# Reordering GpSimd's step, the input loads and the start of an attention and expert-FFN kernel

### What does this kernel compute?

```python
# x, ctx: (64, 64, 128); 16 heads of depth 8; 8 experts, capacity 512 of 4096 tokens
x = x + xattn(value=ctx, key=ctx, query=layernorm(x), mask)      # 64 keys per batch row
z = layernorm(x)
probs = softmax(z @ gate)                                        # 4096 x 8
scores, token_idx = top_k(probs.T, k=512)                        # 512 tokens per expert
h = gelu(einsum("ecd,edh->ech", z[token_idx], W1) + b1)
routed = zeros.at[token_idx].add((h @ W2 + b2) * scores)
x = x + routed + (gelu(z @ Ws1 + bs1) @ Ws2 + bs2)
```

### What does the change do?

GpSimd's xh1 moves from the middle of its step to the front, ahead of the two softmax products, and the chunks of the inverse deviation are cut finer and taken at other steps. The first unit's x is normalised by VectorE. The loads of X after the first go to ScalarE's DMA queue. The bias columns come ready from the host in place of a load of rows, a transposition and a copy. TensorE does the second probability product ahead of the masks, and the one product with a bias column moves behind the first transposes.

```diff
-XCH = ((0, 2), (2, 8), (8, 16), (16, NT))
+XCH = ((0, 2), (2, 8), (8, 16), (16, 24), (24, NT))
@@ SyncE
-            sp.dma_start(X[:, XCH[1][0]:XCH[1][1], :], x_v[:, XCH[1][0]:XCH[1][1], :]).then_inc(x_ld[1], 16)
             sp.dma_start(cin[:, 1], ctx_v[:, UT:2 * UT, :]).then_inc(ctx_ld[1], 16)
...
-            for k in (2, 3):
-                sp.dma_start(X[:, XCH[k][0]:XCH[k][1], :], x_v[:, XCH[k][0]:XCH[k][1], :]).then_inc(x_ld[k], 16)
@@ ScalarE
-            act.dma_start(bias_rows[:], biases).then_inc(q["br_ld"], 16)
+            act.dma_start(bias_c[:], biases).then_inc(q["br_ld"], 16)
+            for k in range(1, len(XCH)):
+                act.dma_start(X[:, XCH[k][0]:XCH[k][1], :], x_v[:, XCH[k][0]:XCH[k][1], :]).then_inc(x_ld[k], 16)
...
-            act.wait_ge(q["pe_bias"], 1)
-            nc.scalar.copy(bias_c[:], psJ[:, 0:NR]).then_inc(q["bias_ok"], 1)
-            act.wait_ge(q["bo2_mm"], 1)
-            act.wait_ge(q["bias_ok"], 1)
-            nc.scalar.activation(bo2[:], psJ[:, 0:1], ACT.Identity, bias=bias_c[:, R_BO:R_BO + 1]).then_inc(q["bo2_ok"], 1)
...
+                    if not s.looped and s.u0 == FIRST:
+                        act.wait_ge(q["bo2_mm"], 1)
+                        nc.scalar.activation(bo2[:], psO[:, 0:1], ACT.Identity, bias=bias_c[:, R_BO:R_BO + 1]).then_inc(q["bo2_ok"], 1)
@@ GpSimd, the step
             def body(s):
+                if s.on(3):
+
+                    wait(pool, "t_xt", s.u(2))
+                    xhat_1(s.u(3), s.par(3))
+                if not s.looped:
+                    for n, k in ((-1, 2), (2, 3)):
+                        if s.u0 == n:
+                            spread_1(k)
                 if s.on(0):
                     normalise(s, 0)
...
-                if not s.looped:
-                    for n, k in ((FIRST, 1), (0, 2), (3, 3)):
-                        if s.u0 == n:
-                            spread_1(k)
-                if s.on(3):
-
-                    wait(pool, "t_xt", s.u(2))
-                    xhat_1(s.u(3), s.par(3))
-                if s.on(-2):
                     wait(pool, "t_x2t", s.u(-3))
...
+                if not s.looped and s.u0 == 3:
+                    spread_1(4)
 
             pool.wait_ge(q["cpool"], 4)
-            pool.wait_ge(x_ld[0], 16)
-            spread_1(0)
-            xhat_1(0, 0)
+            pool.wait_ge(q["v_ve0"], 1)
+            nc.gpsimd.tensor_tensor(rs1[:, 0:UT], ve1[:, 0:UT], mhalf[:, 0:UT], ALU.pow).then_inc(q["pl_rs1"], 1)
+            spread_1(1)
             pipeline(pool, body)
@@ VectorE
-                if not s.looped and 0 <= s.u0 < 3:
-                    if s.u0 == 0:
-                        dve.wait_ge(x_ld[3], 16)
-                    stats_1((16, 21, 26)[s.u0], (21, 26, NT)[s.u0])
+                if not s.looped and 0 <= s.u0 < 4:
+                    dve.wait_ge(x_ld[3 + s.u0 // 2], 16)
+                    stats_1(16 + 4 * s.u0, 20 + 4 * s.u0)
...
             stats_1(*XCH[0])
+            dve.wait_ge(q["v_ag1"], UT)
+            nc.vector.tensor_scalar(ve1[:, 0:UT], mv1[:, 0:UT, 1], EPS, None, ALU.add).then_inc(q["v_ve0"], 1)
+            dve.wait_ge(q["pl_rs1"], 1)
+            for t in range(UT):
+                nc.vector.tensor_scalar(xh1[:, 0, t], X[:, t, :], mv1[:, t, 0:1], rs1[:, t:t + 1], ALU.subtract, ALU.mult).then_inc(q["v_xh0"], 1)
             tables_1()
@@ TensorE
-            pe.wait_ge(q["br_ld"], 16)
-            tr(psJ[:, 0:NR], bias_rows[:], ident[0:NR, 0:NR]).then_inc(q["pe_bias"], 1)
-            pe.wait_ge(q["bias_ok"], 1)
             pe.wait_ge(q["w_ld"], 16)
-            mm(psJ[:, 0:1], wo, bias_c[:, R_BV:R_BV + 1], start=True, stop=True).then_inc(q["bo2_mm"], 1)
-            pe.wait_ge(q["bo2_ok"], 1)
...
                     ins.then_inc(q["t_xt"], 1)
+                    if not s.looped and s.u0 == FIRST:
+                        pe.wait_ge(q["br_ld"], 16)
+                        mm(psO[:, 0:1], wo, bias_c[:, R_BV:R_BV + 1], start=True, stop=True).then_inc(q["bo2_mm"], 1)
...
                 if s.on(-1):
                     p_v(s, 0)
+                if s.on(-1):
+                    p_v(s, 1)
                 if s.on(1) and (s.looped or s.u0 >= 0):
                     masks(s)
-                if s.on(-1):
-                    p_v(s, 1)
```

More of the change, by code:

```diff
@@ L91, in build @@
         ident = cst[:, C_ID:C_ID + P]
-        bias_rows = sb("bias_rows", [NR, P])
         bias_c = sb("bias_c", [P, NR])
@@ L185, in build @@
         psJ = es.enter_context(nc.psum_tensor("psJ", [P, 512], F32))
-        names = """c_ld ct_ld act_tab br_ld w_ld m_ld kb_ld wf_ld x_ld0 x_ld1 x_ld2 x_ld3 ctx_ld0 ctx_ld1 tab_st0 tab_st1
+        names = """c_ld ct_ld act_tab br_ld w_ld m_ld kb_ld wf_ld x_ld0 x_ld1 x_ld2 x_ld3 x_ld4 ctx_ld0 ctx_ld1 tab_st0 tab_st1
             kbd_ld0 kbd_ld1 mst_ld0 mst_ld1 x2_st0 x2_st1
-            pe_bias bias_ok bo2_mm bo2_ok cdve cpool mrow mzero
-            v_st1 v_ag1 pl_ve1 pl_rs1 pl_c1 pl_xh1 v_max v_sub v_sum v_rec a_o pl_pn v_x1 v_st2 v_ag2 pl_ve2 pl_rs2 pl_c2 pl_xh2
+            bo2_mm bo2_ok cdve cpool mrow mzero
+            v_st1 v_ag1 v_ve0 v_xh0 pl_ve1 pl_rs1 pl_c1 pl_xh1 v_max v_sub v_sum v_rec a_o pl_pn v_x1 v_st2 v_ag2 pl_ve2 pl_rs2 pl_c2 pl_xh2
             v_gate a_xt a_k a_q a_v a_exp a_pt a_y a_x2t
@@ L197, in build @@
         q = {n: sem(n) for n in names}
-        x_ld = [q[f"x_ld{k}"] for k in range(4)]
+        x_ld = [q[f"x_ld{k}"] for k in range(len(XCH))]
         ctx_ld = [q["ctx_ld0"], q["ctx_ld1"]]
@@ L471, in spread_1 @@
                 nc.gpsimd.tensor_scalar(ve1[:, c0:c1], mv1[:, c0:c1, 1], EPS, None, ALU.add).then_inc(q["pl_ve1"], 1)
-                pool.wait_ge(q["pl_ve1"], k + 1)
+                pool.wait_ge(q["pl_ve1"], k)
                 nc.gpsimd.tensor_tensor(rs1[:, c0:c1], ve1[:, c0:c1], mhalf[:, c0:c1], ALU.pow).then_inc(q["pl_rs1"], 1)
@@ L479, in xhat_1 @@
                 nc.gpsimd.tensor_tensor(xh1[:, par], x1, mv1[:, bass.ds(UT * u, UT), 0:1].to_broadcast([P, UT, D]), ALU.subtract).then_inc(q["pl_c1"], 1)
-                wait(pool, "pl_c1", u + 1)
+                wait(pool, "pl_c1", u)
                 nc.gpsimd.tensor_tensor(xh1[:, par], xh1[:, par], rs1[:, bass.ds(UT * u, UT)].unsqueeze(2).to_broadcast([P, UT, D]), ALU.mult).then_inc(q["pl_xh1"], 1)
             def body(s):
+                if s.on(3):
[5 more added lines that the diff above has]
+                            spread_1(k)
                 if s.on(0):
@@ L934, in body @@
                     wait(pe, "a_v", s.u(1))
-                    wait(pe, "pl_xh1", s.u(3))
+                    if not s.looped and s.u0 == FIRST:
+                        pe.wait_ge(q["v_xh0"], UT)
+                    wait(pe, "pl_xh1", s.u(2))
                     wait(pe, ctx_ld[s.par(2)], 16 * (s.half(2) + 1))
@@ L1115 @@
               "W1": a["L0_ffn_W1"], "W2": a["L0_ffn_W2"], "Ws1": a["L0_ffn_Ws1"], "Ws2": a["L0_ffn_Ws2"],
-              "weights": np.concatenate(small, axis=1), "biases": np.concatenate([r.reshape(-1, P) for r in rows]),
+              "weights": np.concatenate(small, axis=1), "biases": np.ascontiguousarray(np.concatenate([r.reshape(-1, P) for r in rows]).T),
               "consts": consts, "kbits": kbits}
```

### What did one profiled run look like?

How to read it: one execution, slowest core, us unless ns; L and a number is a source line. 1 busy time by engine, 2 the same in 40 slices (tenths; PEclk the granted TensorE clock), 3 DMA queues, 4 the chain that set the end, 5 groups by cost and what they waited for, 6 DMA issues and landing times.

```text
span 404.1 us, 8399 instructions
## 1 busy us (share of the span) xinstructions
PE 297.1 (74%) x3050; PEld 181.2 (45%) x3050; DVE 213.4 (53%) x595; ACT 186.0 (46%) x312; POOL 219.9 (54%) x216
## 2 busy tenths in 40 slices
PE   3464878678888888888688888988699999693000
PEld 2244656565666556666553333443454454341000
DVE  3376898578888788889616888796000000000000
ACT  2053656466666667666656344433424544240000
POOL 5315466556666666666731111118647888766662
PEclk9997989699999999999999999998769999997555
DMA  6612111011111111111029900000312333332331
GB/s 203 168 34 67 32 31 57 15 58 57 55 42 55 55 51 47 54 41 32 28 66 297 199 26 27 26 28 12 83 37 56 40 42 48 46 27 26 27 31 14
DMA packets 39836, 23.61 MB, mean 58 GB/s; under 512 B 10063, under 2 KB 37376, under 8 KB 39808
## 3 DMA queue, kind: packets, MB, share of 16 engines
q1 hardware_dynamic: 32888, 17.87, 15.5%
q0 software_dynamic: 5632, 4.33, 8.2%
q10 hardware_dynamic: 1288, 1.04, 0.9%
HBM read 12.09 MB, written 6.42 MB: 46 GB/s over the span
## 4 chain that ended last, share of the span: by engine, by line
POOL 27%; PE 26%; issue 23%; DVE 10%; DMA 5%; ACT 5%; SPq 2%; POOLq 0%; ACTq 0%; DVEq 0%
POOL out L554 11%; POOL Pn L531 7%; PE psS L874 5%; DVE junk L696 4%; DMA out<-yo,idx 3%; POOL Pn L465 3%; PE psO L885 3%; PE psT L838 2%; ACT Pn L388 2%; PE psS L826 2%; PE psO L851 2%; PE psJ L1042 2%; DVE sums L619 2%; PE psJ L994 2%; POOL rs L494 2%
## 5 line engine op out<-in xcount | busy, mean ns | idle before, releaser
L465 POOL TENSOR_TENSOR Pn<-Pn,rsum 128x1024 f32<-128x1024 f32 x32 | 60.8, 1902 | 73.4 <-DVE rsum L622 73.3
L361 ACT ACTIVATE hT<-psS,bias_c 128x512 f32<-128x512 f32 x64 | 46.8, 731 | 66.5 <-PE psS L874 66.3
L554 POOL DMA_INDIRECT out<-yo,idx x32 | 50.0, 1564 | 18.5 <-DMA out<-yo,idx 10.0
L619 DVE TENSOR_REDUCE sums<-Pn 128x16 f32<-128x1024 f32 x32 | 38.8, 1214 | 27.0 <-ACT Pn L388 26.6
L531 POOL DMA_INDIRECT Pn<-gather_table,idx x32 | 36.6, 1144 | 20.1 <-DVE idx L773 11.1
L794 DVE TENSOR_TENSOR yo<-psT,Pn 128x512 f32<-128x512 f32 x8 | 5.5, 692 | 76.7 <-DMA out<-yo,idx 51.9
L605 DVE TENSOR_REDUCE mx<-psS 128x16 f32<-128x1024 f32 x32 | 39.0, 1217 | 8.3 <-PE psS L826 8.3
L838 PE MATMUL psT<-cst,Pn 128*128 128x128 f32 x256 | 39.2, 292 | 2.4 <-POOL Pn L465 1.7
L383 ACT COPY PTs<-psT 128x512 f32<-128x512 f32 x64 | 36.0, 592 | 10.5 <-PE psT L838 10.5
L611 DVE TENSOR_TENSOR Pn<-psS,mx 128x1024 f32<-128x1024 f32 x32 | 39.2, 1225 | 2.7
L522 POOL TENSOR_TENSOR yo<-yo,X 128x512 f32<-128x512 f32 x8 | 10.1, 1265 | 52.7 <-ACT yo L377 52.7
(11 more groups left out here) (131 smaller groups left out, 487.3 us busy)
## 6 DMA issues: line engine op xcount, KB each, us to landing
Kbd<-KT SPq DMA_DIRECT2D x64, 32.0 KB, 1.8
gather_table<-xh SPq DMA_DIRECT2D x16, 128.0 KB, 1.9
X2T<-x2Ts SPq DMA_DIRECT2D x16, 128.0 KB, 2.1
w<-W SPq DMA_DIRECT2D x1, 2048.0 KB, 9.0
w<-W SPq DMA_DIRECT2D x8, 256.0 KB, 6.8
out<-yo SPq DMA_DIRECT2D x8, 256.0 KB, 2.3
cin<-ctx SPq DMA_DIRECT2D x15, 128.0 KB, 2.2
X<-x SPq DMA_DIRECT2D x1, 512.0 KB, 4.1
```

The source lines that it names most:

```text
L361: nc.scalar.activation(hT[:, m], psS[:, m], ACT.Gelu_apprx_tanh, bias=bias_c[:, b:b + 1]).then_inc(q["a_h"], 1)
L465: nc.gpsimd.tensor_tensor(pn, pn, rsum[:, pr].unsqueeze(2).to_broadcast([P, H, S]), ALU.mult).then_inc(q["pl_pn"], 1)
L554: pool.indirect_dma_start(out=out_rows, out_offset=bass.IndirectOffsetOnAxis(ap=idx[:, e, i:i + 1], axis=0), in_=yo[:, e % 2, i, :], in_of ...
L619: nc.vector.tensor_reduce(sums[:, pr], Pn[:, s.par(0), pr].rearrange("p (h k) -> p h k", k=S), AX.X, ALU.add).then_inc(q["v_sum"], 1)
```

### How long did it take before?

| | |
|---|---|
| Median of three runs | 407.36 us |
| Profiled execution: its time / its span | 405.94 / 404.1 us |
| PE busy | 297.1 us (74%) |
| DVE busy | 213.4 us (53%) |
| ACT busy | 186.0 us (46%) |
| POOL busy | 219.9 us (54%) |
| Chain that ended last: POOL / PE / issue / DVE | 27% / 26% / 23% / 10% |

### Did it help?

Faster: a run takes 6.6% less time than it did.

The changed kernel takes 381.72 us (median of four runs, 377.72 to 383.28) against 407.49 us before in the same comparison: a ratio of 0.9342, 95% interval 0.9251 to 0.9434. The profiled execution took 382.22 us with a span of 380.4 us. Ratios use executions in the chip's fast state alone; of those reported here only one, the 386.25 us of the last experiment, was in the slow one.

A forecast was written before the change was run, and what follows sets the result against it. No engine was full before; with xh1 moved first, VectorE was to bind the attention pipeline's settled step. Savings of 9 + 8 + 3 = 20 us off 407.4 gave 387.5, said as 388 us, range 380 to 398.

The forecast's parts named there:

- the main mechanism: Attention pipeline: xh1 first in GpSimd's step is ready a step ahead, its loop opens and VectorE binds; about 1.1 us a step.
- the sum of 20 us: Whole kernel: 9 us from eight settled steps, 8 us from the first five and 3 us at the start, off 407.4.
- The settled step: Eight steps of the attention pipeline: from 10.73 to 9.6 us each, VectorE binding, about 9 us less in all.
- The first five steps: Pipeline from 25.20 to 86.62 us: rsqrt chunks leave the chain, 12.3 to about 10.7 us a step, 8 us less.
- The start: Before the first scores: X loads on another queue and bias transposes off TensorE's start, 3 us less, not the whole gap.
- TensorE's new order: TensorE's second probability product ahead of the masks: counted as zero.
- The way to a slower time that was feared: Early loads delay the first keys and a busier TensorE gets less clock: about 412 us; slower by over 1% 0.02.

The follow-up runs named there:

- the last experiment: The changed kernel with TensorE's old order, the masks between the two probability products: 381.73 us (377.87 to 386.25), ratio 0.9279.
- The four variants: Changed kernel with xh1 behind the products (402.02 us), X loads on SyncE (380.39), or TensorE's old order (381.73); kernel before with GpSimd's new step alone (381.22).

### Why was the prediction right?

The forecast was 388 us with a range of 380 to 398; the kernel took 381.72 us against 407.49 before. The direction, the main mechanism and the range held; the sum of 20 us was 5.8 us short of the measured 25.8, with two terms too small and one that did not come.

**The main cause is the place of one pair of GpSimd operations, the normalisation of x for the unit three steps on (xh1).** Behind the two softmax products it closed a loop: products, xh1, TensorE's transposes, ScalarE's copy, the exponential, VectorE's row sums, products. In front of the products it runs while GpSimd waits for VectorE anyway (28.4 us of such waits over eight settled steps before, 14.8 us after) and is ready over 5 us before TensorE wants it. With everything else of the change kept and xh1 alone put back, the kernel took 402.02 us, the settled step (from one unit's row sums to the next, once all chunks are done) went back from 9.10 to 10.79 us, the value of before, and TensorE again stood 1.70 us before its transposes. With GpSimd's new step alone in the kernel before, it took 381.22 us, as little as the whole change (409.36 us before in that comparison). So GpSimd's step, with the chunks and VectorE's statistics that go with it, is all of the measured gain; with xh1 late, the rest of the change was worth 7.3 us (402.02 against 409.36).

**The settled step: right, and sized too small.** It was forecast that VectorE, freed of its wait for the exponential, would bind the step at about 9.5 us, taken as 9.6, for 9 us in eight steps. The step is 9.10 us and the eight steps gave 13.5 us. The step that failed is the single row from which the wait was read and its rounding down: 1.21 us there, taken as 1.1. Over the eight steps VectorE waited 10.5 us for the exponential, 1.0 us for scores and 0.7 us before a small copy, 1.5 us a step in all; of these 12.2 us, 1.1 us are left. Another 2.1 us is VectorE's busy time, 68.43 of 72.80 us now and 70.49 of 86.30 before. With 1.1 us of waits left VectorE binds, as was forecast, but TensorE is as full, busy 69.46 us with 3.2 us of waits.

**The first five steps: right in direction, and sized too small.** 8 us were forecast, from the chunks of inverse deviations (one of 2.93 us) leaving the chain. The five steps went from 61.91 to 49.06 us, 12.85 us less; with xh1 alone put back they took 52.70 us, so 3.6 us of it is again xh1. What the sum left out is TensorE's clock. Three times before, TensorE waited for an xh1, twice with a chunk ahead of it, and then did the next rows at about half pace; the rows at 48.05 us show the pace without that. The first two brackets name no releaser, but the xh1 were done at 36.16 and 58.46 us, just ahead:

```profile
36.26 0.66 PE L938 MATMUL psJ<-cst,xh 128*128 128x128 f32 x2 [4.60 <-issue]
...
37.14 1.91 PE L838 MATMUL psT<-cst,Pn 128*128 128x128 f32 x8
...
48.05 0.41 PE L938 MATMUL psJ<-cst,xh 128*128 128x128 f32 x2 [1.46 <-issue]
...
48.52 1.04 PE L838 MATMUL psT<-cst,Pn 128*128 128x128 f32 x8
...
58.56 0.66 PE L938 MATMUL psJ<-cst,xh 128*128 128x128 f32 x2 [2.64 <-issue]
...
59.44 1.92 PE L838 MATMUL psT<-cst,Pn 128*128 128x128 f32 x8
...
73.83 0.69 PE L938 MATMUL psJ<-cst,xh 128*128 128x128 f32 x2 [5.07 <-POOL xh L481]
...
74.74 1.92 PE L838 MATMUL psT<-cst,Pn 128*128 128x128 f32 x8
```

The granted clock was 0.50 from 36 to 40 us, 0.76 from 60 to 64 and 0.52 from 72 to 76 (0.50 is the lower of its two levels, 1.2 GHz, and 1.00 the upper, 2.4 GHz). The same five groups of rows took 2.80 us at full pace (48.05 to 50.85) and 5.26, 4.27 and 5.17 us in these stretches, so the lower clock cost about 6 us there, an estimate from these rows. In the changed kernel TensorE has no wait over 1.7 us from 30 us to the end of the five steps, and its granted clock stays at 1.00. So part of what looked like the price of the chunks was the price of the slow rows behind TensorE's waits.

**The start: wrong.** 3 us were forecast from moving the X loads out of SyncE's queue and the bias transposition out of TensorE's start. The first scores came at 18.18 us, no sooner than the 17.63 us before (another execution with the old start had 17.98). Two steps of the forecast failed. It took the scores to wait for the keys alone: before, TensorE's mask products, which stand ahead of the scores, waited 5.66 us for the mask's spreading, until 16.81 us, and the scores then only 0.20 us for the keys. And it left out what issuing the loads would cost ScalarE, so the wait was moved and not removed. The spreading of the keys did get quicker, 3.73 us from its first issue to the scores (14.45 to 18.18 us) against 5.62 (12.01 to 17.63). But ScalarE spent 5.35 us issuing the four X loads and 2.43 us on a load of constants, and so copied transposes that were done at 7.03 us only at 11.20 us, and the keys were in SBUF at 14.42 us in place of 11.66. The mask, whose load shares the DMA engines with X, was worked on from 10.11 us where it had been 7.86 us, but the scores did not wait for it here. The Trainium skill, DMA: Bandwidth & Descriptors, section "Issuing engines are not separate DMA queues", says that DMAs of all issuing engines run on the same 16 DMA engines and that several issuers save only the time of initiating them; this trace agrees, with the mask landing over 2 us later and the time of initiating now on ScalarE. The Trainium skill calls that time usually small there; for these four loads it was the 5.35 us. With the X loads back on SyncE the copy came at 7.21 us and the first scores, held by the mask, at 16.51 us, but the time, 380.39 us (377.47 to 381.49), can't be told from that of the change.

**Start and first five steps together** were forecast at 11 us and gave 10.0 us (the row sums of unit 5 at 79.36 us against 89.38); with the 13.5 us of the settled steps and 0.2 us behind them that is the 23.7 us between the spans, 404.1 and 380.4.

**TensorE's new order: right at nothing.** With the masks back between the two products the kernel took 381.73 us and the settled step 9.09 us.

The way to a slower time that was feared, less clock for a busier TensorE, did not come about, and the 412 us given for it had no sum behind it. The granted clock over the settled steps is 1.00 before and after, and in the first steps it rose, from 0.87 to 1.00 (26 to 65 us) and from 0.84 to 1.00 (65 to 87 us): less was granted before the change, where TensorE waited longer.

Not separated is how the 9.2 us of the first five steps that are not xh1's place divide between the chunks' new places, the statistics' new schedule, the clock, and the TensorE pace described in the last section.

### What carries over to other kernels?

In a software pipeline where no engine is full, look for an operation that its user needs a step later but that stands behind the slow work of its engine's step: moved to the front, into time in which the engine waits anyway, it cost nothing that shows here and opened a loop through four engines. To size the gain, add up every wait of the engine that will bind next over several steps, not one row of one step. Look at what the engine does right behind a long wait too: here TensorE's rows behind its longest waits ran at about half pace, so removing these waits also gave back the time of the slow rows. Moving loads to another queue moves their issue time to that engine's instructions; here ScalarE had a copy due, and the move gained nothing that shows.

### What did the runs show of the hardware?

Issuing DMAs can hold an engine for longer than the usual half microsecond: the pieces of ScalarE's 5.35 us in the chain of the changed kernel are

```profile
2.26 0.46 ACTq L333
2.74 0.57 ACTq L333
3.34 1.99 ACTq L333
5.36 2.25 ACTq L333
```

with the first two loads issued in 0.46 and 0.57 us and the last two, behind them in the queue, in 1.99 and 2.25 us.

TensorE can run at about half pace while the profile gives its clock as granted in full. The same four products of the second unit, in the timeline before and then in that of the changed kernel:

```profile
21.36 1.13 PE L950 MATMUL psJ<-xcT,w_all 128*128 128x256 f32 x4 [0.68 <-ACT xcT L396]
```

```profile
21.91 2.07 PE L950 MATMUL psJ<-xcT,w_all 128*128 128x256 f32 x4 [0.67 <-ACT xcT L388]
```

Both profiles grant a clock of 1.00 from 20 to 24 us. The four variants show 2.07 or 2.08 us here as well, the one with the start of the kernel before among them, and that is where all five come to be late at the first row sums against the trace before. What set the pace at 21 us was not tested.

A fall of the granted clock did not always follow an idle stretch. Before, it fell to 0.50 (36 to 40 us) after TensorE had done nothing from 32 to 36 us; but in the variant with TensorE's old order it was 0.62 from 60 to 64 us, and TensorE had been busy for 2.88 of the 4 us before, with no wait longer than 1.09 us. The cause of that fall is open.
